# A sigmoid by exponential and logarithm, a norm's deviations chunk by chunk, and two additions moved between gatings

**Profile.** One profiled execution on the slowest core, in us unless ns is written; L12 is line 12 of the kernel. 1 busy time (PEld: TensorE's weight loads), 2 busy tenths in 40 slices (PEclk: granted clock), 3 DMA queues, 4 the chain that ended last, 5 costly groups with the idle time before them and its releaser, 6 DMA issues.

```text
span 278.4 us, 3821 instructions
## 1 busy us (share of the span) xinstructions
PE 159.8 (57%) x1112; PEld 117.9 (42%) x1112; DVE 201.8 (72%) x687; ACT 132.2 (47%) x327; POOL 107.1 (38%) x125
## 2 busy tenths in 40 slices
PE   0110054737858787989830001999899389898300
PEld 0110041414525445677630001999688256676300
DVE  1989979999868866856238784996277868965706
ACT  2660034655689998765216898044434413232200
POOL 9439900738145434105402001940069700439020
PEclk9999999999978979999985555699999959999955
DMA  6950000011111000009999999992000000165955
GB/s 162 263 124 1 0 0 1 1 38 57 51 55 31 0 0 1 1 2 229 348 309 322 391 384 358 361 385 89 2 0 0 1 0 0 40 180 178 316 175 151
DMA packets 46628, 34.84 MB, mean 125 GB/s; under 512 B 4281, under 2 KB 45441, under 8 KB 46609
## 3 DMA queue, kind: packets, MB, share of 16 engines
q1 hardware_dynamic: 44160, 30.16, 34.8%
q0 software_dynamic: 1728, 4.33, 5.1%
q10 hardware_dynamic: 720, 0.13, 0.2%
HBM read 24.79 MB, written 8.32 MB: 119 GB/s over the span
## 4 chain that ended last, share of the span: by engine, by line
PE 38%; DVE 24%; ACT 18%; DMA 10%; issue 7%; POOL 1%; ACTq 1%; SPq 0%; POOLq 0%; DVEq 0%
PE bank L1074 11%; PE bank L1090 5%; PE bank L1212 5%; ACT xn L380 5%; DMA y_dram<-y_quad 4%; ACT shared L380 3%; PE bank L1187 3%; PE bank L1188 3%; DVE stat L692 3%; DMA z<-y_dram,slot_i 3%; ACT shared L405 3%; PE bank L1052 2%; DMA toep<-y_dram,slot_i 2%; DMA toep<-in_L_attn_b_C_im 2%; ACT x_sorted L412 2%
## 5 line engine op out<-in xcount | busy, mean ns | idle before, releaser
L1187 PE MATMUL bank<-x_sorted,toep 128*128 128x64 f16 x96 | 17.3, 222 | 31.0 <-DVE x_sorted L966 31.0
L692 DVE BATCH_NORM_STATS2 stat<-X 128x6 f32<-128x128 f32 x128 | 27.6, 277 | 4.8 <-DMA X<-in_L_attn_a_x 4.2
L628 POOL TENSOR_TENSOR X<-X,bias_nat 128x512 f32<-128x512 f32 x16 | 20.8, 1316 | 24.8 <-DVE X L1002 19.1
L1074 PE MATMUL bank<-perm,X 128*128 128x368 f32 x64 | 23.1, 525 | 5.3 <-issue 5.3
L1074 PE MATMUL bank<-perm,shared 128*128 128x368 f32 x64 | 25.9, 556 | 0.4 <-ACT x_sorted L412 0.4
L1090 PE MATMUL bank<-w_sorted,x_sorted 128*128 128x128 f32 x184 | 23.4, 281 | 4.3 <-issue 1.9
L374 ACT ACTIVATE rstd<-mv,col 128x4 f32<-128x4 f32 x32 | 9.3, 291 | 34.7 <-DVE mv L695 33.8
L1090 PEld LDWEIGHTS bank<-w_sorted,x_sorted 128*128 128x128 f32 x184 | 21.9, 191 | 6.9 <-issue 4.2
L1187 PEld LDWEIGHTS bank<-x_sorted,toep 128*128 128x128 f16 x96 | 9.9, 103 | 31.2 <-DVE x_sorted L966 31.2
L599 POOL TENSOR_TENSOR mixd<-shared 128x256 f32<-128x256 f32 x8 | 5.8, 725 | 42.9 <-ACT shared L380 42.9
L412 ACT COPY x_sorted<-bank 128x368 f32<-128x368 f32 x16 | 13.1, 820 | 19.0 <-PE bank L1074 19.0
(11 more groups left out here) (211 smaller groups left out, 499.6 us busy)
## 6 DMA issues: line engine op xcount, KB each, us to landing
toep<-tap_dram SPq DMA_DIRECT2D x6, 2048.0 KB, 12.2
y_dram<-y_quad SPq DMA_DIRECT2D x20, 256.0 KB, 2.5
shared<-tap_dram SPq DMA_DIRECT2D x2, 2048.0 KB, 17.8
X<-in_L_attn_a_x SPq DMA_DIRECT2D x8, 256.0 KB, 5.6
out_y<-X SPq DMA_DIRECT2D x8, 256.0 KB, 2.5
w_sorted<-wT SPq DMA_DIRECT2D x23, 64.0 KB, 1.8
y_dram<-y_quad SPq DMA_DIRECT2D x4, 192.0 KB, 2.6
shared<-in_L_ffn_W SPq DMA_DIRECT2D x1, 512.0 KB, 6.6
```

The lines of the kernel that those rows point to most:

```text
L628: tt(xv, xv, bias_nat[:, :, :].unsqueeze(1).to_broadcast([P, PAIR, HALVES, D]), ALU.add).then_inc(s["biased"], 1)
L692: i = nc.vector.bn_stats(stat[which - 1][:, c, q, :], src[:, q, :])
L1074: i = mm(permute_bank(n, e)[:, 0:SLOTS], src[:, e * HALVES + f, :], perm[:, f, :], start=(f == 0), stop=(f == 1))
L1187: mm(o, near[:, :, 0], u, start=True, stop=False)
```

**Starting point.**

- Median of 3 runs: 280.54 us (279.82 to 280.76)
- The profiled execution's own time, and its span: 280.86 us, 278.4 us
- Busy share of the span: PE, DVE, ACT, POOL: 57%, 72%, 47%, 38%
- Chain that ended last, by engine: PE 38%, DVE 24%, ACT 18%, DMA 10%, issue 7%
- Last product with `W_out` ends, first `permute` begins: 218.4 us, 223.6 us from the span's start

**Task.**

```python
def _L0_attn_b_ref(x, ..., D, W_out, b_out, gamma, beta):
    ...                                     # long convolution by FFT: y
    y = y + x * D
    y = jax.nn.gelu(y)
    y = y @ W_out + b_out
    y = y[..., :H] * jax.nn.sigmoid(y[..., H:])
    mu = jnp.mean(y, axis=-1, keepdims=True)
    var = jnp.var(y, axis=-1, keepdims=True)
    return (y - mu) / jnp.sqrt(var + 1e-05) * gamma + beta

x = x + _L0_attn_a_ref(_layernorm(x), ...)
x = x + _L0_ffn_ref(_layernorm(x), tile_sigs, W, b)    # one of 8 experts by position
x = x + _L0_attn_b_ref(_layernorm(x), ...)
x = x + _L0_ffn_ref(_layernorm(x), tile_sigs, W, b)
```

**Modification.** The sigmoid is computed as `exp(-ln(1 + exp(-x)))`, three ScalarE passes in place of one tanh, all from the table that also holds the logarithm of the norm. That table is loaded after the first evacuation. The reciprocal deviations of the fifth norm are made for each chunk, one chunk behind its gate. The additions into `X` of chunks 0 and 1 stand behind the statistics of chunks 6 and 7; the other six follow as before. The first `permute` of the fourth block waits no longer for the last gating, and the even chunks now use the other pair of banks.

```diff
         def permute_bank(n, e):
-            return bank[1 + e if n >= CHUNKS and n % 2 else 5 + e]
+            return bank[1 + e if n >= CHUNKS and n % 2 == 0 else 5 + e]
...
                 if i < CHUNKS:
                     evacuate("tr5", "evac5", "w_done", i, back_to_front=True)
+                if i == 0:
+                    nc.scalar.preload_act_table_set("natural_log_exp_and_others")
                 if i >= 1:
...
                                                  bank[4 + 2 * (c % 2) + k][:, :].rearrange("p (q o) -> p q o", q=2)[:, :, D:2 * D],
-                                                 ACT.Tanh, scale=0.5)
-                    j.then_inc(s["glu_tanh"], 1)
-
-            nc.scalar.preload_act_table_set("natural_log_exp_and_others")
-            act.wait_ge(s["ln5_stats"], CHUNKS)
-            link(nc.scalar.activation(rstd[4][:, :, :], mv[4][:, :, :, 1], ACT.Ln, bias=eps4))
-            nc.scalar.activation(rstd[4][:, :, :], rstd[4][:, :, :], ACT.Exp, scale=-0.5).then_inc(s["ln5_rstd"], 1)
+                                                 ACT.Exp, scale=-1.0)
+                    link(j)
+                    g = glu_t[:, c % 2, :, :]
+                    link(nc.scalar.activation(g, g, ACT.Ln, bias=ones[:, 0:1]))
+                    nc.scalar.activation(g, g, ACT.Exp, scale=-1.0).then_inc(s["glu_gate"], 1)
+                if i >= 2:
+                    make_rstd(5, i - 2, "ln5_stats", "ln5_rstd", i - 2)
+            make_rstd(5, CHUNKS - 1, "ln5_stats", "ln5_rstd", CHUNKS - 1)
...
+            def add3(c):
+                dve.wait_ge(s["ln5_rstd"], c + 1)
+                if c < CHUNKS - 1:
+                    dve.wait_ge(s["y5_scaled"], c + 1)
+                dve.wait_ge(s["beta_added"], c + 1)
+                y = z[:, PAIR * c:PAIR * c + PAIR, :, :].rearrange("p e f d -> p (e f) d")
+                for q in range(TILES):
+                    j = stt(X[:, c, q, :], y[:, q, :], rstd[4][:, c, q:q + 1], X[:, c, q, :], ALU.mult, ALU.add)
+                j.then_inc(s["x3_done"], 1)
...
-                dve.wait_ge(s["glu_tanh"], c + 1)
+                dve.wait_ge(s["glu_gate"], c + 1)
                 for k in range(2):
-                    i = stt(z[:, PAIR * c + k, :, :], glu_t[:, c % 2, 2 * k:2 * k + 2, :], 1.0,
-                            bank[4 + 2 * (c % 2) + k][:, :].rearrange("p (q o) -> p q o", q=2)[:, :, 0:D], ALU.add, ALU.mult)
+                    i = tt(z[:, PAIR * c + k, :, :], glu_t[:, c % 2, 2 * k:2 * k + 2, :],
+                           bank[4 + 2 * (c % 2) + k][:, :].rearrange("p (q o) -> p q o", q=2)[:, :, 0:D], ALU.mult)
...
                 stats(5, y, c, "ln5_stats")
+                if c >= CHUNKS - 2:
+                    add3(c - CHUNKS + 2)
...
-            dve.wait_ge(s["ln5_rstd"], 1)
             for i in range(CHUNKS):
-                if i < CHUNKS:
-                    ...
+                if i >= 2:
+                    add3(i)
...
-            pe.wait_ge(s["y5_made"], CHUNKS)
             for i in range(CHUNKS):
+                if i == 1:
+                    pe.wait_ge(s["y5_made"], CHUNKS)
                 permute(CHUNKS + i)
```

More of the change, by code:

```diff
@@ L230, in build @@
                  "ln4_stats ln4_rstd ln4_nmr squares_ready n4_ready u_hi_done u_ready beta_added conv_half summed gelu_done "
-                 "skip_loaded taps_copied taps_stored_pool ln6_rstd tr5 evac5 w_done glu_tanh ln5_stats ln5_rstd brow_set y5_made y5_scaled x3_done "
+                 "skip_loaded taps_copied taps_stored_pool ln6_rstd tr5 evac5 w_done glu_gate ln5_stats ln5_rstd brow_set y5_made y5_scaled x3_done "
                  "skip_cleared stored dve_step act_step pool_step dve_modes").split()
```

**Effect.** Run time went up by 1.2%.

The changed kernel is slower: against the kernel before the ratio is 1.0115, with a 95% interval of 1.0084 to 1.0146. The medians are 283.5 us (280.83 to 286.63, 20 runs) and 282.77 us (279.49 to 285.22, 20 runs); the ratios in this text leave disturbed runs of either kernel out, which is why they are not the quotients of the medians. The profiled execution has a span of 281.0 us against 278.4 us.

What follows compares the result with a forecast made beforehand. ScalarE was to limit the W_out stage, TensorE's sort working nearly without pause afterwards. A sorting loop 2 to 2.6 us earlier, against 1.3 to 2 us of longer stage, was netted as 1.0 us gain: 279.5 us, 278.0 to 281.4.

Steps and rivals of the forecast that it cites:

- The stage becomes ScalarE's: Eight chunks through W_out: ScalarE needs 2.8 to 2.9 us a chunk, above TensorE's 2.6; seven periods cost 1.3 to 2 us.
- The additions by VectorE's own order: Around the sort's start: gating 0.75, statistics 1.25, an addition 1.1 us; the sorting loop comes 2 to 2.6 us earlier.
- VectorE's wait for the longer gate: Before the sort: VectorE adds chunk 0 while waiting for the gate; without the longer stage, sort about 2.7 us earlier.
- The way to the slower side: W_out stage: linked passes take 3.1 us a chunk, stage grows 3.5 us, time near 281.6 us; slower given 0.15.

**Why the prediction was wrong.**

The forecast was a gain of 1.0 us; the time rose by 1.15%. Two measures are used below: the start of the sort, and the stretch from chunk 1's product with `W_out` to the last expert products, both counted from the start of that product in one profiled execution of each kernel.

**The stage becomes ScalarE's: right.** It was forecast that ScalarE would need 2.8 to 2.9 us a chunk against TensorE's 2.6, and that this would cost 1.3 to 2 us for the stage. The gate's first exponentials begin 2.87 us apart (209.72, 212.60, 215.47 us), and the last product with `W_out` ends 18.68 us behind chunk 1's start against 17.04, 1.64 us later. With the logarithm and the second exponential left out the stretch was 2.98 us shorter than in the changed kernel; that is what the passes cost in all, the longer way of each chunk from its product to its gating included.

**The additions by VectorE's own order: the step that failed.** The prediction priced an addition at 1.1 us, so that the early ones would pay for the passes and 0.4 to 1.5 us more. (Its own terms, a gain of 2 to 2.6 us less a cost of 1.3 to 2, give 0 to 1.3 us; the 1.0 lies within both.) The addition of chunk 0 took 2.97 us. It stands behind the statistics of chunk 6, and the same statistics release GpSimd's scaling of chunk 6, which reads SBUF from 0.16 us later on; VectorE's instruction reads two tensors from SBUF, and twice it ended only when a GpSimd instruction had. The 1.9 us fall on TensorE's wait and on the last gating alike. Nor did the addition quite fit into VectorE's wait for the longer gate, as the prediction had it: with GpSimd's scaling moved out of its way it took 1.11 us, and the last gating, ready on ScalarE at 220.96 us, began at 221.59.

In the kernel before all additions ran after GpSimd had finished (the first at 222.40 us, GpSimd's last scaling ending at 221.43), so no row of them showed it. But the same trace has it near its start, in another operation. Two VectorE products of two SBUF tensors of 128x64 took 1.305 and 0.226 us: the first ran from 23.68 us beside a GpSimd instruction that began at 23.64 and took 1.26 us, the second at 30.81 us between two GpSimd instructions.

```profile
L744 DVE TENSOR_TENSOR toep<-toep 128x64 f32<-128x64 f32 x1 | 1.3, 1305 | 0.0
...
L753 DVE TENSOR_TENSOR toep<-toep 128x64 f32<-128x64 f32 x1 | 0.2, 226 | 0.0
```

**The main cause of the outcome is this hold-up.** With GpSimd's scaling of chunk 6 moved behind the addition, and nothing else, the addition took 1.11 us, the stretch was 0.70 us shorter than before, where the whole change made it 0.91 us longer, and the ratio fell from 1.0118 (1.0058 to 1.0178) to 0.9995 (0.9937 to 1.0052) on the same chip. In the stretch the prediction's sum without the hold-up was thus nearly met, -0.70 us against -1.0, though the sort's clock had a part in that (see what stays open); in the time no gain is shown. Put into the kernel before, by one changed wait of GpSimd that lets its scaling of chunk 6 run beside VectorE's last centring, the same overlap delayed the sort by 1.89 us and gave a ratio of 1.0225 (1.0121 to 1.0329). It is what tips the balance, not the only cost: the passes are the larger item, 2.98 us of the stretch against 1.61 (53.92 - 52.31), and each pass took what was forecast for it.

The Trainium skill, "SBUF — State Buffer", section "Who interferes with whom", states that a VectorE instruction with two SBUF inputs contends with a GpSimd instruction that reads SBUF. By the same section of the Trainium skill, one with at most one SBUF input does not contend, outside of the modes in which it uses two ports. The trace agrees with both: one of the addition's four instructions, 0.34 us where GpSimd stood idle, began 0.08 us behind GpSimd's, took 1.13 us and ended 0.15 us behind it, and the gating kept its 0.75 us, whose second input lies in PSUM. That section of the Trainium skill also states that the order of issue decides which of the two waits. No run here shows GpSimd waiting: its first instruction began 0.16 us behind the first of the addition's four, which took 0.32 us, and took 1.06 us against 1.04.

**The way to the slower side was another one.** The prediction gave linked gate passes of 3.1 us a chunk as the strongest way to a slower kernel; a chunk took 2.87.

**What stays open.** The stretch explains 0.7 to 0.9 us of a ratio that stands for 3.2 us (1.15% of 280.54), and, in the kernel before with the overlap put in, 1.41 us of one that stands for over 6. With GpSimd's scaling moved the ratio stands for -0.1 us where the stretch showed -0.70. So all ratios lie above what the profiles show, and why was not settled. Two things are known to differ between single executions. Chunk 1's product began between 200.18 and 204.50 us in the seven profiles, though up to there the kernels differ only by a table load and the first gate on ScalarE. And the clock at the start of the sort was 0.50 and 0.70 in two profiles of the changed kernel. The kernel before was profiled once, at 0.50, and needed 30.65 us from the start of the sort to the last expert products; with the three-pass sigmoid and the chunk-wise deviations alone, where VectorE does its additions in the same order, it was 29.25 us at 0.71. If most executions of the kernel before were granted the higher clock, its stretch would be some 1.4 us shorter (an estimate from these two), the change dearer by as much, and the -0.70 us above a loss; no run shows whether they were.

**What to carry to other kernels.**

Before an instruction is moved into a gap of its engine, look at what the other engines do in that gap: a duration read where GpSimd stood idle need not hold beside it if the instruction reads two tensors from SBUF (1.1 us became 2.97). One event that releases VectorE's next step and GpSimd's as well makes them meet every time; let the one off the critical path wait for the other (here one wait, 1.88 us at the start of the sort). Instructions of one form with unlike durations in the trace before, as the 1.305 and 0.226 us here, are a sign to look for. A gate that takes more passes costs twice: in the period, 2.87 us against 2.60 with one pass, and on each chunk's way to its gating, 4.50 us from the start of its product against 2.62 for chunk 6.

**What the runs showed of the hardware.**

Beside two GpSimd instructions of 1.04 and 1.26 us, four VectorE instructions of 0.34 us took 2.97 us in both profiles of the changed kernel and 3.10 us in the kernel before with GpSimd's scaling of chunk 6 moved beside VectorE's centring, while GpSimd's own grew from 1.04 to 1.06 us at most: VectorE bore nearly all of it. VectorE instructions with an input in PSUM or with a single input were not held up: the gating kept 0.75 us and four statistics 0.87 to 0.88 us beside GpSimd.

The granted clock at the start of the sort differed between executions of one kernel, and the length of TensorE's wait ahead of it doesn't account for that. In both profiles of the changed kernel TensorE had stood still for 4.75 us, and the sort's first 5.4 us ran at 0.50, which is 1.2 GHz, in one and at a mean of 0.70 in the other. After 5.32 us in the kernel before it was 0.50, after 2.88 us with GpSimd's scaling moved 0.68, and after 6.67 us with the sigmoid and the deviations alone 0.71. The views by stretch of these last two kernels, in this order:

```profile
218.90:221.70 2.80, 0.00 (x0) 0.00 (x0) 2.73 (x15) 2.40 (x7) 1.27 (x2) 1.00 0.00 0
221.70:227.10 5.40, 5.37 (x12) 3.14 (x13) 5.30 (x22) 1.21 (x3) 2.31 (x2) 0.68 0.01 3
```
```profile
226.60:232.00 5.40, 5.36 (x13) 3.23 (x14) 4.18 (x15) 0.82 (x1) 0.00 (x0) 0.71 0.01 3
```

What the lower clock cost depended on who waited for the sort. In the changed kernel VectorE still had the last gating and additions to do, and from the start of the sort to the last expert products it took 30.49 us at 0.50 and 30.32 at 0.70. Where VectorE waited for the sort's first columns, it took 30.65 us at 0.50 (the kernel before) and 29.25 at 0.71 (the sigmoid and the deviations alone).
